# A conv-attention-recurrence kernel on one core: side steps moved to other slots of a hand-written order

## The chip, the cores and the metric
One Trainium2 chip, one of its cores. The metric is the device time of one execution in microseconds, median of three runs. The kernel before: 534.31 us (532.8 to 535.76).

## The reference, cut to what matters
The input x has 4 batches of 64 channels and 32 x 32 positions (1024 tokens). Three layers follow each other, all in float32:

```python
# L0: attention over positions, 32 inner channels, every position sees all
q, k, v = wq @ xf, wk @ xf, wv @ xf            # 32 x 1024 per batch
att = softmax(k^T q, axis=2)                   # 1024 x 1024
x = x + wo @ (att @ v)
# L1 attention: 8 heads of 64, causal
t = tokens(x)
h = layernorm(t)
scores = (h Wq)(h Wk)^T / 8, causal mask, softmax
t = t + concat(attn @ (h Wv)) @ Wo
# L1 FFN: projection, batch norm over all tokens, then a recurrence
Wx = batchnorm(layernorm(t) @ W^T) * gamma + beta
y_t = sigmoid(Wx_t + y_{t-1} @ V^T)            # over 1024 steps
t = t + y
```

## The kernel before, in words
The work before the recurrence is cut into items of 128 keys by 512 queries. A *unit* is one batch of the convolution layer's attention (units 0 to 3, 16 items each) or one pair of heads of one batch of the causal attention (units 4 to 19, four a batch, 18 items each; the two heads of the pair use the upper and lower 64 rows of the array). Item number and *slot* number are the same count: unit v of the causal attention begins at slot 64 + 18 (v - 4). Items of the two heads of a pair are done together, so in the causal attention the even slots carry them. I write "slot +6" for the sixth slot of whatever unit runs.

Every engine walks the same list of slots (`for g in range(FIRST_SLOT, LAST_SLOT)`, L705, L874, L1151, L1387) and puts in each slot what is due there. An engine executes its instructions in that order. In a slot of the causal attention

- TensorE (L705 to L731) does: the weighted sums of the items six slots back (`pe_sums`, L605), the side steps of this slot (`pe_aux`), the causal masks and the products for the row maxima of the *next* unit (`pe_max_masks` L487, `pe_maxes` L511), and the scores of this slot (`pe_scores`, L540).
- VectorE (L1151 to L1177) does: row maxima in their transposed form or outputs that are due (`dve_outputs`, L1013 and L1017), the two maxima over 512 columns (`dve_prep`, L942), after the last of a unit the reduction to row maxima (L948), the low part of a half's sums (`dve_sums`, L1031), the low parts of the other side steps (`dve_aux`, queries L999, keys L1003), LayerNorm statistics (`dve_norms`).
- ScalarE (L874 to L880) does: the copies of the side steps (queries L842, keys L848), the copy of a closed half's sums (`act_sums`, L860), the two exponentials of the slot (L810).
- GpSimd (L1387 to L1410) does: addition of outputs to the tokens (L1326), causal masks on the probabilities (L1312), the normalization itself (`pool_ln1`, `pool_ln3`).

A float32 value is kept as a high and a low fp16 part: ScalarE writes the high part as a cast out of PSUM, VectorE then the low part, and only after that the PSUM bank is released (`s_aux_used`).

The *side steps* (`AUXES`, L181) are listed with their slots. Queries of unit v (`queries`, two steps of 512) are made a unit and a half to two units ahead: slots -34 and -31 of unit v are slots +2 and +5 of unit v - 2. The sums of a half of 512 queries are closed in slot +10 (first half) and in slot +4 of the next unit (second half, slot 22); then ScalarE and VectorE split them (`s_sums`) and TensorE multiplies them by the value matrix (`outputs`, L664, L665, L667), one step for each head of the pair. `OUTPUT_SLOTS` gives the slots of these four steps: two for the first half, two for the second, of which the last fall in the next unit (27 is +9, 30 is +12). The transpose of the row maxima stands in slot +14 (L643). A unit makes the maxima for its successor in slots -6 to +10.

From slot 64 on (`RING_BEFORE`) every side step takes the same bank, L1489; before that four banks go round. `pe_aux` first waits for the release of the step that had the bank (`pe_wait_bank`, L462), and an outputs step also waits for `s_sums` (L660).

```python
        if _g < RING_BEFORE:
            _take_bank(_step, len(BANK_OF) % 4)
        else:
            _take_bank(_step, 2 if _step[0] == "aux" else _step[1] % 2)
```

The LayerNorms are by-work in the same slots: statistics on VectorE (`LN1_SLOT`, `LN3_SLOT`, `LAST_STATS_SLOT`), the start of the reciprocal root (`LN1_START_SLOT`), Newton steps and the normalization on GpSimd (`LN1_APPLY_SLOT`), transposes of the keys (`KEY_SLOTS`) and of the FFN input and its first product (`LN3_TRANSPOSE_SLOTS`, `WX_SLOTS`) as side steps. After the last slot come the rest of the FFN's input, the batch norm and the recurrence, solved by sweeps over all 1024 steps at once.

Of the kernel before, what the change touches and what calls it, by code (L numbers as in the profile page):

```python
# [85 lines left out]
PROJECTIONS = ((False, 0), (True, 0), (True, 1), (False, 1))  # L86
PROJECT_SLOTS = (-19, -17, -15, -10)
CONV_MAXT_SLOTS, CONV_VALUES_SLOT, CONV_VALUES_SLOT_0 = (-4, 4), -2, 2
QUERY_SLOTS = (-34, -31)
QUERY_SLOTS_1 = (-27, -25)  # L90
ATTN_MAXT_SLOT = -4
OUTPUT_SLOTS = (15, 17, 27, 30)
LAST_OUTPUT_SLOTS = (14, 17, 23, 24)
FIRST_SLOT = -12

LN1_GROUPS = ((0, 1), (1, 2), (2, B))
LN1_SLOT = (22, 62, 96)
LN1_PACE = (0, 1, 2)  # L100
LN1_START_SLOT = (22, 74, 127)
LN1_APPLY_SLOT = (23, 83, 144, 214)
KEY_SLOTS = ((32, 35), (89, 93), (157, 161), (227, 229))
MATRIX_SLOTS = (8, 10, 24, 26)
LN3_SLOT = (158, 230, 300)
LN3_PAIR_SLOT = 244
LN3_THIRD_SLOT = 316
LN3_TRANSPOSE_SLOTS = (257, 263)
WX_SLOTS = (265, 269)

LAST_STATS_SLOT = 353


def first_slot(v):
    return CONV_ITEMS * v if v < B else CONV_ITEMS * B + 2 * ATTN_ITEMS * (v - B)
# [36 lines left out]
def half_of(v, c, r):  # L152
    return v * NC + c if v < B else B * NC + (v - B) * 2 * NC + 2 * c + r
# [8 lines left out]
def output_slots(v):  # L162
    return [first_slot(v) + s for s in (OUTPUT_SLOTS if v < UNITS - 1 else LAST_OUTPUT_SLOTS)]

# [8 lines left out]
def prep_slots(v):  # L173
# [10 lines left out]
       for c, s in enumerate(CONV_MAXT_SLOTS)]  # L184
    + [(first_slot(v) + ATTN_MAXT_SLOT, 0, "max_transpose", v) for v in range(B, UNITS)]
    + [(first_slot(v) + s, 1, "project", 4 * v + k) for v in range(1, B) for k, s in enumerate(PROJECT_SLOTS)]
    + [(first_slot(v) + (CONV_VALUES_SLOT if v else CONV_VALUES_SLOT_0), 1, "conv_values", v) for v in range(B)]
    + [(first_slot(v) + s, 1, "queries", 2 * v + c) for v in range(B, UNITS)
       for c, s in enumerate(QUERY_SLOTS_1 if v == B else QUERY_SLOTS)]
    + [(g, 1, "outputs", 4 * (v - B) + k) for v in range(B, UNITS) for k, g in enumerate(output_slots(v))]  # L190
    + [(g, 2, "matrix", k) for k, g in enumerate(MATRIX_SLOTS)]
    + [(g, 3, "keys", 2 * b + c) for b in range(B) for c, g in enumerate(KEY_SLOTS[b])]
    + [(g, 4, "ln3_transpose", k) for k, g in enumerate(LN3_TRANSPOSE_SLOTS)]
    + [(g, 4, "wx", k) for k, g in enumerate(WX_SLOTS)]
)
# [32 lines left out]
def build(nc, x_cm, x_tm, conv_w, conv_vo, attn_w, ffn, gb, const, out):  # L228
# [5 lines left out]
    with ctx:  # L234
# [799 lines left out]
        def rsqrt_start(r, v):  # L1034
            return nc.vector.tensor_scalar(r.bitcast(i32), v.bitcast(i32), -0.5, 1597463007.0, ALU.mult, ALU.add)
# [13 lines left out]
        def dve_ln1_tiles(tiles):  # L1049
            for b, t in tiles:  # L1050
                ins = nc.vector.bn_stats(stats[:, b * NT + t, :], tok[:, (t * B + b) * C:(t * B + b + 1) * C])
            link(ins)
            for b, t in tiles:
                ins = nc.vector.bn_aggr(mv1[:, b * NT + t, :], stats[:, b * NT + t, :])
            link(ins)

        def dve_ln1_start(group):
            b0, b1 = LN1_GROUPS[group]
            cols = slice(b0 * NT, b1 * NT)
            link(nc.vector.tensor_scalar_add(var1[:, cols], mv1[:, cols, 1:2].rearrange("p t c -> p (t c)"), LN_EPS))  # L1060
            rsqrt_start(rstd1[:, cols], var1[:, cols]).then_inc(s_rstd1, 1)

        def dve_ln3_tile(b, t, first):
            if first:
                nc.vector.wait_ge(s_added, (B + (b + 1) * H) * NC)
            link(nc.vector.bn_stats(stats3[:, t, :], tok[:, (t * B + b) * C:(t * B + b + 1) * C]))
            link(nc.vector.bn_aggr(mv[:, t * B + b, :], stats3[:, t, :]))
# [4 lines left out]
        def ln3_rstd(step, b0, b1, t0=0, t1=NT, ready=None):  # L1072
            v, r, w = ln3_views(b0, b1, t0, t1)
            if step == 0:
                link(nc.vector.tensor_scalar_add(v, mv4[:, t0:t1, b0:b1, 1], LN_EPS))
                dve_rsqrt_start(r, v)
            else:
                dve_newton(r, v, w, ready if step == 3 else None)

        def ln3_views_of_half(k, b0, b1):  # L1080
            tiles = slice(k * TPC, (k + 1) * TPC)
            shape = [P, TPC, b1 - b0, C]
            x, y = (a[:].rearrange("p (t b c) -> p t b c", b=B, c=C)[:, tiles, b0:b1, :] for a in (tok, xh3))
            mean = mv4[:, tiles, b0:b1, 0:1].to_broadcast(shape)
            scale = rstd[:].rearrange("p (t b) -> p t b", b=B)[:, tiles, b0:b1].unsqueeze(3).to_broadcast(shape)
            return x, y, mean, scale

        def dve_norms(g):
            for group, (b0, b1) in enumerate(LN1_GROUPS):
                tiles = [(b, t) for b in range(b0, b1) for t in range(NT)]  # L1090
                if g == LN1_SLOT[group]:
                    nc.vector.wait_ge(s_added, b1 * NC)
                now = [tile for n, tile in enumerate(tiles) if g == LN1_SLOT[group] + n * LN1_PACE[group]]
                if now:
                    dve_ln1_tiles(now)
                if g == LN1_START_SLOT[group]:
                    dve_ln1_start(group)
            for b in range(B - 1):
                t, odd = divmod(g - LN3_SLOT[b], 2)
                if 0 <= t < NT and not odd:  # L1100
                    dve_ln3_tile(b, t, t == 0)
            for slot, b0, b1 in ((LN3_PAIR_SLOT, 0, 2), (LN3_THIRD_SLOT, 2, 3)):
                if g == slot:
                    v, r, _ = ln3_views(b0, b1, 0, NT)
                    link(nc.vector.tensor_scalar_add(v, mv4[:, :, b0:b1, 1], LN_EPS))
                    rsqrt_start(r, v).then_inc(s_rstd3, 1)
            if g == LAST_STATS_SLOT:
                nc.vector.wait_ge(s_added, half_of(UNITS - 1, 0, 1) + 1)
                last_stats(0)
            if 0 < g - LAST_STATS_SLOT <= 4:  # L1110
                ln3_rstd(g - LAST_STATS_SLOT - 1, B - 1, B, 0, TPC)
            if g == LAST_STATS_SLOT + 5:
                x, y, mean, scale = ln3_views_of_half(0, B - 1, B)
# [3 lines left out]
        def last_stats(c):  # L1117

            for t in range(c * TPC, (c + 1) * TPC):
                ins = nc.vector.bn_stats(stats3[:, t, :], tok[:, (t * B + B - 1) * C:(t + 1) * B * C])  # L1120
            link(ins)
            for t in range(c * TPC, (c + 1) * TPC):
                ins = nc.vector.bn_aggr(mv[:, t * B + B - 1, :], stats3[:, t, :])
            link(ins)
# [217 lines left out]
        def pool_ln1(b):  # L1342

            tiles = slice(b * NT, (b + 1) * NT)
            nc.gpsimd.wait_ge(s_rstd1, min(b, 2) + 1)
            if b < len(LN1_GROUPS):
                group = slice(LN1_GROUPS[b][0] * NT, LN1_GROUPS[b][1] * NT)
                pool_newton(rstd1[:, group], var1[:, group], nwt1[:, group])
            nc.gpsimd.wait_ge(s_added, (b + 1) * NC)
            if b >= 2:  # L1350
                nc.gpsimd.wait_ge(s_values, first_slot(B + (b - 1) * PAIRS))
            x, again = xh[b % 2][:, :, 0, :], xh[b % 2][:, :, 1, :]
            pool_link(nc.gpsimd.tensor_tensor(out=x, in0=tok3[:, :, b * C:(b + 1) * C],
                                              in1=mv1[:, tiles, 0:1].to_broadcast([P, NT, C]), op=ALU.subtract))
            pool_link(nc.gpsimd.tensor_tensor(out=x, in0=x,
                                              in1=rstd1[:, tiles].unsqueeze(2).to_broadcast([P, NT, C]), op=ALU.mult))
            pool_link(nc.gpsimd.memset(xh[b % 2][:, :, 0, 0:1], 1.0))
            pool_link(nc.gpsimd.tensor_copy(again, x))
            pool_link(nc.gpsimd.tensor_copy(xh_hi[b % 2][:], x))
            nc.gpsimd.tensor_tensor(out=xh_lo[b % 2][:], in0=x, in1=xh_hi[b % 2][:],  # L1360
                                    op=ALU.subtract).then_inc(s_xt, 1)
# [7 lines left out]
        def _(pool):  # L1369
# [17 lines left out]
            for g in range(0, LAST_SLOT):  # L1387
# [8 lines left out]
                for b in range(B):  # L1396
                    if g == LN1_APPLY_SLOT[b]:
                        pool_ln1(b)
                for n, slot in enumerate((LN3_PAIR_SLOT, LN3_THIRD_SLOT)):
                    if g == slot + 4:  # L1400
# [5 lines left out]
                for k in range(NC):  # L1406
                    if g == LN3_PAIR_SLOT + 8 + 4 * k:
                        pool_ln3(k, 0, 2, s_l3)
                    if g == LN3_THIRD_SLOT + 8 + 4 * k:
                        pool_ln3(k, 2, 3, s_l3t)  # L1410
# [140 lines left out]
```

## Time and profile before

| | |
|---|---|
| time, median of 3 runs | 534.31 us |
| the profiled execution | 534.31 us, span 532.3 us |
| TensorE busy | 474.3 us (89%) |
| VectorE busy | 396.4 us (74%) |
| ScalarE busy | 302.9 us (57%) |
| GpSimd busy | 210.6 us (40%) |
| mean granted TensorE clock | 0.962 |

How to read it: the span is from the first to the last instruction. Busy times of different engines lie beside each other. PE is TensorE (its matmuls), DVE is VectorE, ACT is ScalarE, POOL is GpSimd. The granted clock is a share of 2.4 GHz.

### The profile page before, as it was taken

What the parts mean: (1) busy time and instruction counts of PE and PEld (TensorE: products, weight loads), DVE (VectorE), ACT (ScalarE), POOL (GpSimd) and SP (SyncE); (2) the same over time, 40 slices, a digit from 0 to 9 for tenths busy, and PEclk for the clock granted to TensorE, in tenths of its full rate; (3) what the DMA queues carried; (4) which work ended last, traced back from release to release, by engine and by line L of the source; (5) the groups of instructions that cost most, each with busy time, mean ns of one, the idle gap of its engine ahead of it and who ended that gap; (6) DMA issues with size and microseconds to landing.
All of it is one profiled execution on the core that took longest, in us unless ns stands there. A gap on an engine that the chain in (4) does not pass through costs nothing.

```text
span 532.3 us, 12424 instructions
## 1 busy us (share of the span) xinstructions
PE 474.3 (89%) x4787; PEld 228.7 (43%) x4787; DVE 396.4 (74%) x912; ACT 302.9 (57%) x560; POOL 210.6 (40%) x359
## 2 busy tenths in 40 slices
PE   3789788899979999999999998999899999995784
PEld 1266555564334444444444443444344444433321
DVE  5878779778748988769877786987668797238756
ACT  3389777675535454645556555455546546552792
POOL 2967876551533132641313352155132316530003
PEclk9699999899989999999999999999999999996887
DMA  8300000000000000000000000000000000000002
GB/s 220 97 2 3 2 21 1 2 3 0 3 6 15 3 2 2 2 2 22 2 2 1 2 3 8 14 3 2 2 2 1 2 2 2 2 1 2 0 0 79
DMA packets 3721, 7.17 MB, mean 13 GB/s; under 512 B 1200, under 2 KB 1744, under 8 KB 3536
## 3 DMA queue, kind: packets, MB, share of 16 engines
q1 hardware_dynamic: 3216, 5.41, 3.9%
q10 hardware_dynamic: 448, 0.98, 0.7%
q8 instruction: 38, 0.62, 0.5%
q14 instruction: 19, 0.16, 0.1%
HBM read 4.15 MB, written 1.05 MB: 10 GB/s over the span
## 4 chain that ended last, share of the span: by engine, by line
PE 60%; DVE 25%; issue 6%; POOL 5%; ACT 3%; DMA 1%; DVEq 0%; SPq 0%; POOLq 0%; ACTq 0%
PE bank L605 18%; PE bank L540 13%; DVE attn_partial_max L942 9%; PE bank L511 6%; PE bank L487 4%; DVE conv_partial_max L936 3%; DVE queries_low L999 3%; PE bank L465 2%; PE bank L564 1%; PE bank L480 1%; PE bank L664 1%; PE bank L466 1%; PE bank L525 1%; PE bank L665 1%; PE bank L667 1%
## 5 line engine op out<-in xcount | busy, mean ns | idle before, releaser
L810 ACT ACTIVATE probs<-bank 128x512 f32<-128x512 f32 x352 | 195.6, 599 | 158.7 <-PE bank L540 144.6
L942 DVE TENSOR_REDUCE attn_partial_max<-bank 128x1 f32<-128x512 f32 (+2 forms) x288 | 185.3, 685 | 49.8 <-PE bank L511 48.3
L605 PE MATMUL bank<-probs,ln_out 128*64 128x512 f32 (+3 forms) x768 | 155.6, 506 | 0.0
L1312 POOL TENSOR_SCALAR_AFFINE_SELECT probs<-probs 128x256 f32<-128x256 f32 x128 | 49.9, 408 | 148.9 <-ACT probs L810 148.9
L1326 POOL TENSOR_TENSOR tokens<-scaled_outputs,tokens 128x256 f32<-128x256 f32 x71 | 51.7, 728 | 87.6 <-DVE scaled_outputs L1017 87.4
L605 PEld LDWEIGHTS bank<-probs,ln_out 128*64 128x64 f32 x768 | 42.5, 136 | 54.0 <-issue 36.5
L1304 POOL TENSOR_TENSOR probs_low<-probs,probs_high 128x512 f16<-128x512 f32 x48 | 54.9, 1159 | 22.6 <-ACT probs_high L814 22.2
L511 PE MATMUL bank<-attn_keys_high,queries_high 64*128 64x512 f16 (+3 forms) x384 | 57.2, 328 | 3.9 <-DVE attn_partial_max L942 2.3
L540 PE MATMUL bank<-queries_high,attn_keys_high 64*128 64x512 f16 (+3 forms) x384 | 56.8, 324 | 0.0
L540 PE MATMUL bank<-queries_high,attn_keys_low 64*128 64x512 f16 (+3 forms) x384 | 56.8, 324 | 0.0
L540 PE MATMUL bank<-queries_low,attn_keys_high 64*128 64x512 f16 (+3 forms) x384 | 56.7, 324 | 0.0
L936 DVE TENSOR_REDUCE conv_partial_max<-bank 128x1 f32<-128x512 f32 x64 | 42.8, 687 | 8.7 <-PE bank L480 7.9
L1017 DVE TENSOR_TENSOR scaled_outputs<-bank,reciprocal_denominators 128x256 f32<-128x256 f32 x72 | 30.6, 425 | 8.0 <-DVE reciprocal_denominators L1013 0.9
L664 PE MATMUL bank<-value_matrix_high,sums_high 64*128 64x65 f16 x256 | 30.3, 193 | 4.2 <-DVE sums_low L1031 2.5
L664 PEld LDWEIGHTS bank<-value_matrix_high,sums_high 64*128 64x128 f16 x256 | 23.6, 95 | 22.4 <-issue 14.3
L511 PEld LDWEIGHTS bank<-attn_keys_high,queries_high 64*128 64x128 f16 x384 | 18.2, 94 | 34.8 <-DVE attn_partial_max L942 29.5
L487 PE MATMUL bank<-identity_and_causal_mask 64*128 64x128 bf16 x512 | 29.4, 219 | 2.0 <-DVE attn_partial_max L942 1.9
L665 PE MATMUL bank<-value_matrix_low,sums_high 64*128 64x64 f16 x256 | 30.2, 191 | 0.0
L667 PE MATMUL bank<-value_matrix_high,sums_low 64*128 64x65 f16 x256 | 30.2, 192 | 0.0
L814 ACT ACTIVATE probs_high<-bank 128x512 f16<-128x512 f32 x48 | 29.5, 615 | 0.0
L487 PEld LDWEIGHTS bank<-identity_and_causal_mask 64*128 64x128 bf16 x512 | 15.9, 94 | 31.7 <-DVE attn_partial_max L942 17.8
L480 PE MATMUL bank<-conv_keys,queries_high 128*128 128x512 f16 x64 | 25.4, 421 | 3.4 <-DVE conv_value_matrix_low L986 2.7
(198 smaller groups left out, 754.8 us busy)
## 6 DMA issues: line engine op xcount, KB each, us to landing
x_channels<-in_x_cm SPq DMA_DIRECT2D x6, 256.0 KB, 8.2
tokens<-in_x_tm SPq DMA_DIRECT2D x1, 1024.0 KB, 11.9
out<-ln_channels SPq DMA_DIRECT2D x4, 256.0 KB, 2.0
attn_weights<-in_attn_w ACTq DMA_DIRECT2D x1, 512.0 KB, 8.2
attn_keys_split<-attn_keys_high SPq DMA_DIRECT2D x4, 128.0 KB, 2.3
attn_keys_split<-attn_keys_low SPq DMA_DIRECT2D x4, 128.0 KB, 2.3
queries_high<-minus_max_rows SPq DMA_DIRECT2D x32, 2.0 KB
x_channels<-in_x_cm ACTq DMA_DIRECT2D x2, 128.0 KB, 3.3
```

The source lines that it names most:

```text
L487: nc.tensor.matmul(blocks[r], masks[rows(r), half, 0, :], masks[rows(r), half, 1, :], start=opens and half == 0, stop=False, skip_group_ch ...
L511: last[r] = nc.tensor.matmul(prep_bank(m + r)[:, at * P:(at + tiles) * P], q[rows(r), t * P:(t + 1) * P], xs_hi[rows(r), b * N + j0 * P:b ...
L540: last[r] = nc.tensor.matmul(ST[(i + r) % ST_RING][:, at * P:(at + tiles) * P], keys[rows(r), b * N + j * P:b * N + (j + 1) * P], queries[ ...
L605: last[r] = nc.tensor.matmul(sums_bank(c)[rows(r), cols], x, p[:, (i + r) % ring, src], start=opens and n == 0, stop=n == len(products) - ...
L664: nc.tensor.matmul(o, hi, pr_hi[rows(r), h, :], start=True, stop=False, skip_group_check=True)
L665: nc.tensor.matmul(o[:, 0:C], hi, pr_lo[rows(r), h, :], start=False, stop=False, skip_group_check=True)
L810: ins = nc.scalar.activation(e32[:, i % E_RING, :], o[:], ACT.Exp, scale=scale)
L936: nc.vector.reduce_max(cmx[v % 2][:, t, part:part + 1], o[:], AX).then_inc(s_prep_used, 1)
L942: nc.vector.reduce_max(dst, o[:].rearrange("p (n w) -> p n w", n=n), AX).then_inc(s_prep_used, 1)
L1304: nc.gpsimd.tensor_tensor(out=p_lo[:, i % P_RING, :], in0=e32[:, i % E_RING, :], in1=p_hi[:, i % P_RING, :], op=ALU.subtract).then_inc(s_r ...
L1312: nc.gpsimd.affine_select(out=e, in_=e, pattern=[[0, 2], [1, P]], compare_op=ALU.is_ge, fill=0.0, base=0, channel_multiplier=-1).then_inc( ...
L1326: nc.gpsimd.tensor_tensor(out=dst, in0=scaled[:, half % S_RING, :, :], in1=dst, op=ALU.add).then_inc(s_added, 1)
```

## The change
Only the slots of steps move. Queries of later units go from slots +2 and +5 to +4 and +8, outputs of the first half from +15 and +17 to +12 and +16, those of the second half from +9 and +12 of the next unit to +6 and +10. The statistics, the start and the application of the first LayerNorm move by up to four slots for some batches, two of the key transposes, the statistics of the last LayerNorm, its first FFN products and the statistics of the last batch likewise. The functions that issue the steps are the same.

```diff
-QUERY_SLOTS = (-34, -31)
-QUERY_SLOTS_1 = (-27, -25)
-ATTN_MAXT_SLOT = -4
-OUTPUT_SLOTS = (15, 17, 27, 30)
-LAST_OUTPUT_SLOTS = (14, 17, 23, 24)
+QUERY_SLOTS, QUERY_SLOTS_1 = (-32, -28), (-27, -25)
+ATTN_MAXT_SLOT, OUTPUT_SLOTS, LAST_OUTPUT_SLOTS = -4, (12, 16, 24, 28), (12, 14, 24, 25)
...
-LN1_SLOT = (22, 62, 96)
-LN1_PACE = (0, 1, 2)
-LN1_START_SLOT = (22, 74, 127)
-LN1_APPLY_SLOT = (23, 83, 144, 214)
-KEY_SLOTS = ((32, 35), (89, 93), (157, 161), (227, 229))
+LN1_SLOT, LN1_PACE = (22, 66, 96), (0, 1, 2)
+LN1_START_SLOT = (22, 75, 129)
+LN1_APPLY_SLOT = (23, 80, 144, 216)
+KEY_SLOTS = ((32, 34), (89, 93), (157, 161), (227, 231))
 MATRIX_SLOTS = (8, 10, 24, 26)
-LN3_SLOT = (158, 230, 300)
-LN3_PAIR_SLOT = 244
-LN3_THIRD_SLOT = 316
-LN3_TRANSPOSE_SLOTS = (257, 263)
-WX_SLOTS = (265, 269)
-
-LAST_STATS_SLOT = 353
+LN3_SLOT = (153, 225, 297)
+LN3_PAIR_SLOT = 243
+LN3_THIRD_SLOT = 315
+LN3_TRANSPOSE_SLOTS, WX_SLOTS = (257, 263), (261, 267)
+
+LAST_STATS_SLOT = 349
```

## Rows read from the trace of the kernel before

**Rows 1.** Busy time by stretch (us from:to, length, engines, PEclk granted clock).

```profile
160.65:434.32 273.67, 264.67 (x2778) 118.03 (x2776) 216.13 (x483) 148.73 (x273) 89.88 (x184) 1.00 0.02 4
295.45:317.12 21.67, 21.53 (x232) 9.57 (x230) 16.54 (x34) 12.03 (x23) 10.50 (x18) 1.00 0.01 2
317.12:342.29 25.17, 22.84 (x240) 10.42 (x238) 18.90 (x44) 13.14 (x25) 5.86 (x12) 1.00 0.05 12
150.31:153.72 3.41, 3.41 (x28) 1.66 (x26) 2.00 (x4) 0.74 (x3) 0.09 (x1) 0.50 0.00 0
```

**Rows 2.** Waits of TensorE's matmuls, 122 to 456 us: total us, times, longest.

```profile
PE bank L685 <- POOL ln_out_low L1360: 3.5, 1, 3.5
PE bank L685 <- DVE queries_low L999: 2.6, 2, 1.3
PE bank L511 <- DVE attn_partial_max L942: 2.3, 5, 0.6
PE bank L487 <- DVE attn_partial_max L942: 1.9, 5, 0.5
PE bank L694 <- DVE queries_low L999: 1.3, 1, 1.3
```

**Rows 3.** Timeline of TensorE in unit 12 (start, us, what, count).

```profile
304.51 1.08 PE L605 MATMUL bank<-probs,ln_out 128*64 128x384 f32 x8
305.53 0.39 PE L511 MATMUL bank<-attn_keys_high,queries_high 64*128 64x512 f16 x2
...
306.51 0.39 PE L465 MATMUL bank<-attn_keys_split,qk_matrix_high 128*128 128x512 f16 x1
...
307.04 1.08 PE L605 MATMUL bank<-probs,ln_out 128*64 128x512 f32 x4
...
311.56 1.08 PE L605 MATMUL bank<-probs,ln_out 128*64 128x256 f32 x8
...
313.65 1.08 PE L605 MATMUL bank<-probs,ln_out 128*64 128x512 f32 x4
314.66 0.20 PE L664 MATMUL bank<-value_matrix_high,sums_high 64*128 64x65 f16 x1
...
316.11 1.08 PE L605 MATMUL bank<-probs,ln_out 128*64 128x512 f32 x4
```

**Rows 4.** Timeline of VectorE in unit 12.

```profile
305.17 0.68 DVE L999 TENSOR_TENSOR queries_low<-bank,queries_high 128x512 f16<-128x512 f32 x1
305.95 1.29 DVE L942 TENSOR_REDUCE attn_partial_max<-bank 128x1 f32<-128x512 f32 x2
...
313.11 1.29 DVE L942 TENSOR_REDUCE attn_partial_max<-bank 128x1 f32<-128x512 f32 x2 [0.54 <-PE bank L511]
...
314.63 0.68 DVE L1031 TENSOR_TENSOR sums_low<-bank,sums_high 128x512 f16<-128x512 f32 x1
...
315.52 0.42 DVE L1017 TENSOR_TENSOR scaled_outputs<-bank,reciprocal_denominators 128x256 f32<-128x256 f32 x1
```

**Rows 5.** Timeline of ScalarE in unit 12.

```profile
303.42 0.60 ACT L842 ACTIVATE queries_high<-bank 128x512 f16<-128x512 f32 x1 [0.46 <-PE bank L466]
...
305.67 0.60 ACT L860 ACTIVATE sums_high<-bank 128x512 f16<-128x512 f32 x1
```

**Rows 6.** Timeline of TensorE at the key transposes of unit 13.

```profile
325.89 0.39 PE L465 MATMUL bank<-attn_keys_split,qk_matrix_high 128*128 128x512 f16 x1 [0.80 <-DVE attn_keys_low L1003]
...
329.02 0.66 PE L685 MATMUL bank<-constants,ln_out 128*128 128x128 f32 x4 [1.32 <-DVE queries_low L999]
329.61 1.08 PE L605 MATMUL bank<-probs,ln_out 128*64 128x384 f32 x8
```

**Rows 7.** Timelines of ScalarE and VectorE behind the last sums.

```profile
478.46 0.60 ACT L860 ACTIVATE sums_high<-bank 128x512 f16<-128x512 f32 x1 [2.05 <-PE bank L605]
...
480.06 0.69 DVE L1031 TENSOR_TENSOR sums_low<-bank,sums_high 128x512 f16<-128x512 f32 x1
...
484.37 0.42 DVE L1115 TENSOR_TENSOR ln_tokens<-ln_tokens,ln_rstd 128x256 f32<-128x256 f32 x1
```

## The prediction

> **What bounds the kernel now.** I read the busy time by stretch first [rows 1], taken between two transposes of the row maxima, which stand once in every attention unit. The reader is to see in it that a plain unit of 21.67 us keeps TensorE busy for 21.53 us and VectorE for 16.54 us at a granted clock of 1.00. Twelve units, numbers 6 to 17, take 273.67 us together, half of the run. In that stretch the time is the length of TensorE's queue: a step that is only moved gains nothing, and a step at which TensorE waits costs what it waits. Then I read the waits of TensorE [rows 2]: in the whole attention part they are few, 3.5 us at the transposes of keys that wait for GpSimd, 2.6 us at two key transposes that wait for the low part of a query projection, 2.3 us at maxima. Then the timeline of one plain unit, number 12, engine by engine [rows 3 to 5], and two places in it where one side step stands close behind another [rows 6].
>
> Two rules of the code decide the rest. From slot 64 on all side steps (query projection, outputs, transposes) share one PSUM bank, so each waits until VectorE or ScalarE has released what the one before it left. And VectorE takes, in each slot, outputs first, then the two maxima, then the row maxima, then the low part of the sums, then that of the queries.
>
> **The change, part by part.** No instruction is added or removed. First, what the moves cost by themselves: a query projection in front of the next sums lengthens a slot by 0.53 us (306.51 to 307.04, [rows 3]); between sums and maxima I give it the same. Outputs take twelve small matmuls, about 0.36 us: the slot with them lasts 313.65 to 316.11, 2.46 us, against 2.09 for the one before (311.56 to 313.65). The change of place alone I take as 0, with 0.1 us a unit to either side.
>
> Now the waits. I write times from the start of the sums in slot +4 of a unit, as row 304.51 is one. In the old order slot +4 holds sums, maxima, scores, and the projection behind them; the next sums start at 2.53.
>
> *Slot +6.* In the new order the projection stands in slot +4 ahead of the maxima: sums 0 to 1.02, the projection's matmuls start at 1.02, those of the maxima 0.53 later, 1.55 to 1.95. VectorE starts its maxima 0.03 us after those matmuls end (305.53 and 0.39 against 305.95, [rows 4]), so 1.98 to 3.27 (1.29 for two). ScalarE copies the projection and then the sums, 0.60 us each; the first copy follows the end of its matmuls, some 0.6 us after their start [rows 5], so the two are done by 2.9, inside the maxima. Then VectorE makes the sums' low part, 0.68 us, to 3.95, and the queries' low part, 0.68 us, to 4.63 [rows 4]. Slot +6 starts its own sums at 2.53, and 1.01 us later, at 3.54, TensorE now has outputs (until now at +9). They need the bank that the queries' low part releases: with about 0.1 us from VectorE to TensorE they start at 4.74. TensorE waits 1.20 us, and behind it stand the maxima and scores of +6, which VectorE and ScalarE then lack. [Rows 6] show such a wait as it is today: the key transposes at 329.02 stand right behind a projection and wait 1.32 us for its low part.
>
> *Slot +10.* After the wait VectorE does the outputs to 6.02 and the maxima of +6 to 7.24. Slot +8 starts at 6.07 and has the second projection: start 7.09, maxima 7.62 to 8.01, VectorE's maxima 8.04 to 9.33, queries' low part to 10.01, seen by TensorE at 10.12. The sums of +10 start at 8.60, and the outputs behind them would start at 9.62: 0.50 us of waiting.
>
> *Slot +12.* Today VectorE's maxima of slot +10 start at 313.11 and the sums' low part runs 314.63 to 315.31, while TensorE stands at outputs at 314.66 [rows 3, 4]. Those outputs belong to an earlier half; from now on the outputs in slot +12 are of the half whose sums closed in slot +10, and need exactly that low part. As the trace stands this is 315.31 plus 0.11 less 314.66, 0.76 us. In the new order VectorE has in slot +10 also outputs ahead of its maxima: outputs start at 10.12, end 0.54 later, reciprocal and scaling take it to 11.40 (315.52 and 0.42 are 1.28 after 314.66), maxima to 12.62, row maxima 0.23, low part to 13.53. TensorE is at the outputs at 12.57 and sees it at 13.64: 1.07 us.
>
> *Slots +14 to +2* follow without a wait but 0.03 us. Together a plain unit has 2.80 us of waits where it has 0.21 today (the maxima of slot +8, behind the low part of the projection in +5; five such waits make the 2.3 us in [rows 2], others hide under the weight loads). Its length is 21.67 - 0.21 + 2.80 = 24.26 us. Units in which VectorE also gathers LayerNorm statistics are longer than plain ones today; in the new order the statistics fit into the waits, so I give them 24.26 too. The lower bound for the three waits together is 0.76 us a unit (the one that the trace shows of itself), the upper bound 3.3 us (0.17 us more in each of three outputs on VectorE).
>
> *Units with transposes.* Four key transposes, two LayerNorm-3 transposes and two FFN products stay in the stretch, at about 0.59 us of TensorE each (329.02 to the sums behind it at 329.61, [rows 6]), 4.7 us. What moves is who stands behind whom. Today two key transposes and one FFN product wait 1.32 us each behind a projection. New: keys at 157 and 161 have a projection in the next slot, which waits for their low part (today 0.80 us at 325.89 [rows 6]; I take 1.0 and 0.9), keys at 231 stand behind the projection at 230 and its sums' low part (1.8 us more than the plain unit has), the FFN product at 267 likewise with 1.3. Sum 5.0 us. So the twelve units take 12 x 24.26 + 4.7 + 5.0 = 300.8 us against 273.67: **+27.1**.
>
> *Unit 5.* GpSimd's LayerNorm of batch 1 moves from slot 83 to 80. Today TensorE waits 3.5 us for it [rows 2]. Starting earlier would save up to 3.5 us, but GpSimd now does it ahead of the causal mask of slot 82, whose probabilities the sums of slot 88 need, so most of it becomes a wait one slot earlier. The new waits at +6 vanish under it, those at +10 and +12 stay. Value -0.6, bounds -3.5 and +1.5.
>
> *Units 4 and 18.* Unit 4 has only the wait at +12 (0.76, less 0.21): +0.6. Unit 18 has no projections: at +6 it waits for the sums' low part alone, 0.74, and at +12 1.07: +1.8.
>
> *Unit 19 and the tail.* The statistics of the last batch's first half move from slot 353 to 349, with the Newton steps and the normalization behind them. Today the low part of the last sums starts at 480.06 though ScalarE's copy ended at 479.06, as the Newton step stood ahead of it: 1.0 us. The two normalization passes, the second 0.42 us at 484.37, stand ahead of the last addition [rows 7]: 0.8 more. TensorE has no maxima here and waits for nothing else. -1.9, bounds -3 and 0.
>
> *Convolution part.* There the projections move by a few slots and the ring has four banks; I take 0, bounds -1.5 and +1.5, since no wait of this sort is among those of [rows 2].
>
> **Sum.** 27.1 - 0.6 + 0.6 + 1.8 - 1.9 = +27.0 us. The profiled execution took 534.31 us with a span of 532.3, and it is also the median of the three, so the forecast is 561.3 us, 5.1% slower.
>
> **Rivals.**
> *Faster.* The moves take away the waits of today, and VectorE releases the bank before TensorE gets there. The mechanism would be that the steps in even slots let VectorE run ahead of the dates I have drawn. Gained would be 3.5 + 2.6 + 1.3 at transposes, 0.8 behind keys, 2.3 + 1.9 at maxima, 1.9 in the tail, some 14 to 15 us: 520 us. It decides from where the new waits are under 1 us a unit. Against it: the low part of the sums ends at 315.31 on the old dates already, behind TensorE's 314.66, and nothing in the change puts it earlier. 5%.
> *Half the waits.* If the waits of +6 and +10 are mostly not there (the queries' low part done between the two maxima dates, or outputs held back less), what stays is 0.76 to 1.07 at +12 and a little: 1.4 us a unit, +12 us, 546 us. For it: ScalarE's copies are early. Against it: VectorE's order is fixed, its maxima come first. 11%.
> *Nothing to be measured,* 534 us: new waits and removed ones cancel. This needs 1 us a unit, below what the +12 wait alone takes. 2%.
> *The clock falls.* [Rows 1] show a stretch of 3.41 us at clock 0.50, the 1.2 GHz level, that began about 1.2 us after TensorE had stood still for 3.5 us before the keys of unit 5; in it work goes at half speed, so each such stretch costs 1.7 us. If the three waits of a unit brought one stretch in each of 14 units, it would be +24 us: 585 us. Against it: units with waits of 1.32 us and 0.80 us (317.12 to 342.29, [rows 1]) kept 1.00. 4%. The Trainium skill (TensorE: Matmul & The Clock Gate, A second HAM failure mode: psum-queue depth-cycling) tells of kernels where frequent short idle gaps at PSUM banks make the clock swing between its two levels; by that rule this rival would be the forecast, by the trace it is not.
>
> **Chances and range.** Forecast 78%, the others 5, 11, 2 and 4. The range is 547 to 572: its lower end lies just above the half-waits case, its upper one is 3.3 us of waits in place of 2.8 in fourteen units (+7) and the upper bounds of unit 5 and the convolution part. A measurement of this kernel can tell about 0.5% from no change: faster 0.05, within it 0.03, slower 0.92.
>
> **What would show it.** In the profile after: the waits of TensorE list outputs (L664) behind the low parts of queries (L999) and of sums (L1031), 13 to 15 times each, at about 1.2, 0.5 and 1.1 us; the distance between two transposes of row maxima is 24.3 us in a plain unit, with TensorE still busy for 21.5; the tail from the last sums on is 1 to 2 us shorter. Wrong would be the forecast if L664 shows no wait, if a plain unit stays at 21.5 to 22 us, or if the granted clock in it is below 1.00.

## The result, and the profile after

The changed kernel takes 561.65 us (median of 4 runs, 559.98 to 562.24) against 533.55 us: ratio 1.052, 95% interval 1.047 to 1.057. The forecast was 561.3 us. The profiled execution took 564.71 us with a span of 562.8 us, 3 us above the median, so the differences read from its trace add up to 30.5 us and not to 28.

The stretches, again from one transpose of row maxima to the next, with their length, busy times and granted clock:

```profile
130.40:161.31 30.91, 24.53 (x239) 11.31 (x237) 17.89 (x36) 12.89 (x25) 12.76 (x30) 0.94 0.04 10
161.31:464.62 303.31, 271.24 (x2779) 121.32 (x2777) 216.13 (x487) 147.16 (x273) 90.06 (x184) 0.98 0.01 3
285.19:309.14 23.95, 21.70 (x232) 9.73 (x230) 16.60 (x34) 11.91 (x23) 5.98 (x12) 1.00 0.01 1
333.09:362.60 29.51, 25.99 (x240) 11.54 (x238) 20.12 (x50) 13.00 (x25) 5.99 (x12) 0.88 0.05 10
347.80:354.62 6.82, 6.64 (x36) 2.56 (x36) 3.13 (x10) 1.68 (x3) 0.72 (x1) 0.50 0.18 38
387.32:416.49 29.17, 25.92 (x238) 11.08 (x238) 18.01 (x37) 13.41 (x25) 5.99 (x12) 0.94 0.01 2
402.60:405.60 3.00, 3.00 (x19) 1.06 (x20) 0.75 (x2) 0.60 (x1) 0.00 (x0) 0.50 0.00 0
464.62:486.59 21.97, 20.34 (x222) 9.38 (x220) 14.87 (x34) 10.92 (x21) 10.89 (x28) 1.00 0.01 2
486.59:562.80 76.21, 57.86 (x354) 24.65 (x352) 41.91 (x128) 43.01 (x79) 12.86 (x21) 0.87 0.04 14
```

The third row is a plain unit, number 11 (unit 12, from 309.14 to 333.09, has the same 23.95 us): 23.95 us where [rows 1] have 21.67, with TensorE busy 21.70 us (21.53 before) and VectorE 16.60 (16.54). The work is the same, 2.3 us more of TensorE's time are now waiting. The first row is unit 5, the second units 6 to 17: 303.31 against 273.67 us. The fourth is unit 13 with two key transposes, the fifth a spell in it at clock 0.50, the 1.2 GHz level. The sixth is unit 15, with one LayerNorm-3 transpose and both FFN products, the seventh the inside of a second such spell. The last two are unit 18 and the tail.

The waits of TensorE's matmuls from 118 to 490 us (total, times, longest), which answer to [rows 2]. All lines of this kernel's build function carry numbers 5 lower than before: L659 is the outputs, L1026 the sums' low part, L994 that of the queries.

```profile
PE bank L659 <- DVE sums_low L1026: 15.4, 15, 1.4
PE bank L659 <- DVE queries_low L994: 13.7, 23, 1.0
PE bank L600 <- POOL probs L1307: 4.5, 1, 4.5
PE bank L460 <- DVE attn_keys_low L998: 2.1, 3, 0.8
PE bank L680 <- DVE queries_low L994: 2.0, 1, 2.0
PE bank L689 <- DVE queries_low L994: 1.9, 1, 1.9
PE bank L506 <- DVE attn_partial_max L937: 0.6, 2, 0.3
```

The first two rows are nearly the whole loss: 38 waits, 29.1 us. The last row shows what the change took away at the maxima (2.3 us before). Three places of unit 12 on TensorE's timeline, at slots +6, +10 and +12, in brackets the idle time before and its cause:

```profile
317.36 1.08 PE L600 MATMUL bank<-probs,ln_out 128*64 128x384 f32 x8
...
319.89 1.08 PE L600 MATMUL bank<-probs,ln_out 128*64 128x512 f32 x4
321.88 0.20 PE L659 MATMUL bank<-value_matrix_high,sums_high 64*128 64x65 f16 x1 [0.91 <-DVE queries_low L994]
...
327.12 0.20 PE L659 MATMUL bank<-value_matrix_high,sums_high 64*128 64x65 f16 x1 [0.32 <-DVE queries_low L994]
...
330.66 0.19 PE L659 MATMUL bank<-value_matrix_high,sums_high 64*128 64x65 f16 x1 [1.01 <-DVE sums_low L1026]
```

and VectorE beside it, answering to [rows 4]:

```profile
319.34 1.29 DVE L937 TENSOR_REDUCE attn_partial_max<-bank 128x1 f32<-128x512 f32 x2 [1.24 <-PE bank L506]
320.54 0.68 DVE L1026 TENSOR_TENSOR sums_low<-bank,sums_high 128x512 f16<-128x512 f32 x1
321.14 0.68 DVE L994 TENSOR_TENSOR queries_low<-bank,queries_high 128x512 f16<-128x512 f32 x1
...
326.38 0.68 DVE L994 TENSOR_TENSOR queries_low<-bank,queries_high 128x512 f16<-128x512 f32 x1
...
329.83 0.68 DVE L1026 TENSOR_TENSOR sums_low<-bank,sums_high 128x512 f16<-128x512 f32 x1
```

Each wait ends just behind the end of one VectorE instruction: at +6 321.14 + 0.68 = 321.82 and 321.88, at +10 327.06 and 327.12, 0.06 us each, and at +12 330.51 and 330.66, 0.15 us. VectorE itself did not become busier; it was asked earlier.

### The profile page after: what moved, and what is told of

Same layout as the page of the kernel before. It is cut to its first block, busy times and chain, and to the rows that moved or that the text cites. A ratio compares the mean times of both kernels' runs of the same rounds, so it can differ in the third digit from the quotient of the medians.

```text
span 562.8 us, 12422 instructions
## 1 busy us (share of the span) xinstructions
PE 479.1 (85%) x4787; PEld 231.8 (41%) x4787; DVE 395.0 (70%) x912; ACT 300.8 (53%) x560; POOL 210.4 (37%) x359
## 4 chain that ended last, share of the span: by engine, by line
PE 57%; DVE 31%; POOL 4%; issue 4%; ACT 2%; DMA 1%; DVEq 0%; SPq 0%; POOLq 0%; ACTq 0%
PE bank L600 16%; PE bank L535 11%; DVE attn_partial_max L937 11%; PE bank L506 6%; DVE conv_partial_max L931 3%; DVE queries_low L994 3%; DVE sums_low L1026 3%; PE bank L659 3%; PE bank L482 3%; PE bank L460 2%; PE bank L461 2%; DVE scaled_outputs L1012 2%; PE bank L559 2%; PE bank L662 1%; PE bank L475 1%
## 5 line engine op out<-in xcount | busy, mean ns | idle before, releaser
L600 PE MATMUL bank<-probs,ln_out 128*64 128x512 f32 (+3 forms) x768 | 157.7, 511 | 4.6 <-POOL probs L1307 4.5
L506 PE MATMUL bank<-attn_keys_high,queries_high 64*128 64x512 f16 (+3 forms) x384 | 61.2, 330 | 1.9 <-DVE values_low L990 0.7
L535 PE MATMUL bank<-queries_high,attn_keys_high 64*128 64x512 f16 (+3 forms) x384 | 61.2, 327 | 0.0
L535 PE MATMUL bank<-queries_high,attn_keys_low 64*128 64x512 f16 (+3 forms) x384 | 60.9, 325 | 0.0
L535 PE MATMUL bank<-queries_low,attn_keys_high 64*128 64x512 f16 (+3 forms) x384 | 60.9, 325 | 0.0
L659 PE MATMUL bank<-value_matrix_high,sums_high 64*128 64x65 f16 x256 | 30.8, 195 | 33.4 <-DVE sums_low L1026 17.8
L659 PEld LDWEIGHTS bank<-value_matrix_high,sums_high 64*128 64x128 f16 x256 | 23.2, 95 | 81.3 <-issue 47.2
L1008 DVE RECIPROCAL reciprocal_denominators<-bank 128x4 f32<-128x4 f32 x72 | 13.1, 182 | 52.4 <-PE bank L662 49.8
L506 PEld LDWEIGHTS bank<-attn_keys_high,queries_high 64*128 64x128 f16 x384 | 21.7, 94 | 28.6 <-DVE attn_partial_max L937 16.5
L482 PE MATMUL bank<-identity_and_causal_mask 64*128 64x128 bf16 x512 | 31.9, 218 | 0.0
L660 PE MATMUL bank<-value_matrix_low,sums_high 64*128 64x64 f16 x256 | 30.5, 192 | 0.0
L837 ACT ACTIVATE queries_high<-bank 128x512 f16<-128x512 f32 x32 | 19.2, 599 | 18.2 <-PE bank L461 18.2
```

The costliest lines, as they stand in the source:

```text
L482: nc.tensor.matmul(blocks[r], masks[rows(r), half, 0, :], masks[rows(r), half, 1, :], start=opens and half == 0, stop=False, skip_group_ch ...
L506: last[r] = nc.tensor.matmul(prep_bank(m + r)[:, at * P:(at + tiles) * P], q[rows(r), t * P:(t + 1) * P], xs_hi[rows(r), b * N + j0 * P:b ...
L535: last[r] = nc.tensor.matmul(ST[(i + r) % ST_RING][:, at * P:(at + tiles) * P], keys[rows(r), b * N + j * P:b * N + (j + 1) * P], queries[ ...
L600: last[r] = nc.tensor.matmul(sums_bank(c)[rows(r), cols], x, p[:, (i + r) % ring, src], start=opens and n == 0, stop=n == len(products) - ...
L659: nc.tensor.matmul(o, hi, pr_hi[rows(r), h, :], start=True, stop=False, skip_group_check=True)
```

## The experiments

The theory: from slot 64 on a side step must find the one bank released, and an outputs step its sums split; both are done by VectorE behind its two maxima, so a step placed in the very next even slot waits. The rivals: the moved normalization, key and statistics steps carry the loss; or TensorE would wait at the next step anyway.

All times below are medians, ratios are to the kernel before with 95% intervals. "Plain unit" is unit 12 of the profile, here from its first sums to those of the next unit.

### The two lines alone

```diff
# on the kernel before
-QUERY_SLOTS = (-34, -31)
+QUERY_SLOTS = (-32, -28)
-OUTPUT_SLOTS = (15, 17, 27, 30)
+OUTPUT_SLOTS = (12, 16, 24, 28)
```

> The kernel before with two of its constants changed: QUERY_SLOTS to (-32, -28) and OUTPUT_SLOTS to (12, 16, 24, 28); normalization, key and tail slots as before. Theory (the loss is the waits of the side steps behind low parts on VectorE, at slots +6, +10 and +12): the whole loss of the full change is here, and what the full change gained elsewhere (the 3.3 us ahead of slot 72 and 1.3 us in the tail by its trace) is missing, so 561 to 566 us, with 15 or 16 waits of L664 behind L1031 of about 1.1 us and 23 or so behind L999. Rival (the moved normalization, key and statistics steps carry the loss): 534 to 545 us.

Measured 558.51 us, ratio 1.050 (1.043 to 1.056), plain unit 23.96 us; the outputs wait 15 times for sums and 26 times for queries, 14.8 and 16.4 us. So the two constants make 25 of the 28 us. The time is 2.5 us below the expected range, as I had counted gains of the other edits that they do not bring (below). Unit 13 is 26.2 us here against 29.5 us in the full change.

### The two lines undone

```diff
# on the changed kernel
-QUERY_SLOTS, QUERY_SLOTS_1 = (-32, -28), (-27, -25)
+QUERY_SLOTS, QUERY_SLOTS_1 = (-34, -31), (-27, -25)
# and OUTPUT_SLOTS back to (15, 17, 27, 30)
```

> The changed kernel with QUERY_SLOTS back at (-34, -31) and OUTPUT_SLOTS back at (15, 17, 27, 30); all its other new slots stay. Theory: no wait behind the low parts in plain units, a plain unit at 21.67 us again; what remains of the change gains 3.3 us ahead of slot 72 and 1.3 us in the tail and loses about 1 us at key transposes and FFN product that now share slots with a projection, so 529 to 532 us. Rival (the rest carries the loss): 550 us or more.

Measured 538.81 us, ratio 1.011 (1.006 to 1.015). The plain unit is back at 21.68 us, as the theory has it. But the whole is 7 us above the upper end of what I expected: the other new slots cost something of their own beside the old ones, and the gain ahead of slot 72, which I had put at 3.3 us, was 1.0 in this execution. Its waits show it:

```profile
PE bank L600 <- POOL probs L1307: 3.7, 1, 3.7
PE bank L680 <- DVE queries_low L994: 3.2, 2, 1.8
...
PE bank L689 <- DVE queries_low L994: 1.9, 1, 1.9
PE bank L689 <- DVE scaled_outputs L1012: 1.0, 1, 1.0
```

The FFN product at 261 (L689) now shares a slot with an outputs step and waits 1.0 us for its bank, that at 267 and the keys at 231 share one with a projection (1.9 and 1.8 us, where the steps of before had 1.3), and the last unit's outputs at +12 share one with those of unit 18 (slot +12 of unit 19 takes 3.46 us against 2.12). Waits are not all of it: unit 15 takes 28.85 us against 25.69, and 1.5 us of these 3.2 are longer waits. Behind the wait of 1.9 us the granted clock stood at 0.50 from about 381.7 to 385.0 us, which is about the other half.

### One outputs step from +12 to +13

```diff
# on the changed kernel
-OUTPUT_SLOTS = (12, 16, 24, 28)
+OUTPUT_SLOTS = (13, 16, 24, 28)
```

> The changed kernel with one number changed: the first outputs step of a half stands at +13, behind the maxima and scores of +12, in place of +12. Theory: the wait of 1.07 us behind the sums' low part goes in 15 units (16 us if nothing takes its place). But VectorE then makes those outputs behind the maxima of +12, and the transpose of the row maxima at +14 needs their bank: about 0.45 us of new wait, and 0.16 us at the masks of +12. So about 0.46 us a unit is saved, 7 us: 552 to 557 us. Rival (the wait at +12 is no cause, TensorE would wait at the next step in any case): no change, 560 to 563 us. If nothing takes the wait's place: 545 us.

Measured 556.76 us, ratio 1.044 (1.038 to 1.051): within the range, 5 us less than the changed kernel, not 16. In the attention part two of the outputs' 15 waits for sums are left, both in unit 18 and 0.7 us together, and a new one is in the list:

```profile
PE bank L659 <- DVE queries_low L994: 13.8, 23, 1.0
PE bank L600 <- POOL probs L1307: 4.5, 1, 4.5
PE bank L638 <- DVE scaled_outputs L1012: 4.0, 7, 1.1
```

L638 is the transpose of the row maxima at +14. It now stands one slot behind the outputs, and waits for the same bank. In the plain unit slot +12 falls from 3.52 to 2.61 us and slot +14 rises from 2.41 to 2.61, 23.24 us in all. The wait was a real cause. What its removal gives back goes in part into the next step: 0.2 of 0.91 us in the plain unit, all of it in unit 6, where VectorE also gathers statistics and slot +14 takes 3.57 us in place of 2.45.

### The projections alone back

```diff
# on the changed kernel
-QUERY_SLOTS, ... = (-32, -28), ...
+QUERY_SLOTS, ... = (-34, -31), ...
```

> The changed kernel with QUERY_SLOTS alone back at (-34, -31), that is +2 and +5. Theory: the outputs at +6 still stand behind a projection's low part, but one that ends at 4.39 in place of 4.63 us of slot +4, so about 0.75 to 0.95 us of waiting there in place of 0.97; none at +10 (0.38 today); 1.07 at +12 stays. About 0.5 us a unit less, and a little more at key transposes: 553 to 558 us. Rival (the place of the projections, not that of the outputs, carries the loss): below 540 us.

Measured 558.94 us, ratio 1.047 (1.042 to 1.052), plain unit 23.79 us: less gained than the 0.5 us a unit expected, and the median is 1 us above the range. TensorE's timeline of unit 12 tells why:

```profile
323.78 0.20 PE L659 MATMUL bank<-value_matrix_high,sums_high 64*128 64x65 f16 x1 [0.84 <-DVE queries_low L994]
326.40 0.39 PE L506 MATMUL bank<-attn_keys_high,queries_high 64*128 64x512 f16 x2 [0.21 <-DVE attn_partial_max L937]
331.92 0.19 PE L659 MATMUL bank<-value_matrix_high,sums_high 64*128 64x65 f16 x1 [1.02 <-DVE sums_low L1026]
```

The wait at +10 (0.32) is gone as expected. But with the outputs at +6 late, VectorE's maxima of +6 are late too, and the maxima of +8 wait for them: I had left that out. Not the place of projections alone, but each pair of neighbours counts.

### The projections alone moved

```diff
# on the kernel before
-QUERY_SLOTS = (-34, -31)
+QUERY_SLOTS = (-32, -28)
```

> The kernel before with QUERY_SLOTS alone at (-32, -28), that is +4 and +8; outputs stay at +9, +12, +15, +17. Theory (a side step waits for the low part of the one before it, because both have one bank): the outputs at +9 now stand right behind the projection at +8, whose low part ends about 4.0 us into slot +8 while TensorE is there at 2.4: 1.6 us of waiting in slot +8, nothing at +6, +10 or +12; a plain unit 23.0 to 23.2 us, 549 to 556 us in all. Rival (the loss belongs to the places of the outputs): 531 to 536 us.

Measured 547.31 us, ratio 1.027 (1.020 to 1.034), plain unit 22.98 us: 2 us below the range's lower end, and the mechanism as expected. (This and the next are medians of two runs.) There is one wait in the plain unit, and it is where the sums have long been split and only the bank is missing:

```profile
321.35 0.20 PE L664 MATMUL bank<-value_matrix_high,sums_high 64*128 64x65 f16 x1 [1.33 <-DVE queries_low L999]
```

1.33 us at +9 for the 1.6 expected; thirteen of them make 17.5 us.

### The low part of the queries twice

```diff
# on the changed kernel, VectorE's step for queries
+        nc.vector.tensor_tensor(out=spare[v % 2][:], in0=bank[:], in1=q_hi[...][:, cols], op=ALU.subtract)
         nc.vector.tensor_tensor(out=q_lo[...][:, cols], in0=bank[:], in1=q_hi[...][:, cols],
                                 op=ALU.subtract).then_inc(s_aux_used, 1)
# and two spare tiles; [...] is cut
```

> The changed kernel, with each low part of a query projection preceded by one more VectorE subtraction of the same size (0.68 us) into a spare tile. Theory: what TensorE waits for at +6 and +10 is VectorE's end of that low part in program order, so both waits grow by 0.68 us (slot +6 from 3.31 to about 4.0, slot +10 from 2.84 to about 3.5 us in a plain unit), +12 stays at 3.5; a plain unit 25.3 us, and with the key and FFN steps behind a projection 578 to 583 us in all. Rival (the waits come from ScalarE's copies or from TensorE's own length, VectorE has 7 us to spare in a unit): 561 to 566 us.

Measured 579.49 us, ratio 1.087 (1.080 to 1.095), 17.8 us more than the changed kernel. Unit 12:

```profile
333.13 0.20 PE L660 MATMUL bank<-value_matrix_high,sums_high 64*128 64x65 f16 x1 [1.51 <-DVE queries_low L996]
338.98 0.20 PE L660 MATMUL bank<-value_matrix_high,sums_high 64*128 64x65 f16 x1 [0.91 <-DVE queries_low L996]
342.51 0.19 PE L660 MATMUL bank<-value_matrix_high,sums_high 64*128 64x65 f16 x1 [1.02 <-DVE sums_low L1028]
```

The waits go from 0.91 and 0.32 to 1.51 and 0.91, by 0.60 each, and that of +12 stays. VectorE is busy 17.79 of 25.15 us in that unit. An engine with 7 us to spare in 25 sets the time, through one release. No run gave a side step a bank of its own, so what more banks would bring is not shown.

### The first LayerNorm earlier, in GpSimd's gap

```diff
# on the kernel before
-LN1_APPLY_SLOT = (23, 83, 144, 214)
+LN1_APPLY_SLOT = (23, 76, 144, 214)
```

> The kernel before with the application of the first LayerNorm of batch 1 at slot 76 in place of 83, into the slots +5 to +15 in which GpSimd has no causal masks to make. Theory (in slots 80 and 83 alike GpSimd's 8.3 us stand ahead of a mask or of the key transposes, whence the 3.5 us wait of the kernel before and the 4.5 us of the changed one): the wait goes, unit 5 falls from 28.7 to about 23.5 us, the spell at the 1.2 GHz level behind it with it: 527.5 to 530 us. Rival (the key transposes wait for something else, as the release of their bank): 532 us or more.

Measured 527.47 us, ratio 0.989 (0.983 to 0.995). The time lies at the lower end of the range. Unit 5 falls from 28.7 to 24.8 us, 1.3 us short of what I expected, and its granted clock is 1.00 in place of 0.94. The gap was narrower than I had written: the item of slot +14 has a causal mask too, and its probabilities are what the sums of the next unit's slot +2 need (slot 84 here). GpSimd began its Newton steps only at 130.36 us, when VectorE's start of the reciprocal root (slot 74) was there, and reached that mask at 138.62:

```profile
138.62 1.12 POOL L1312 TENSOR_SCALAR_AFFINE_SELECT probs<-probs 128x256 f32<-128x256 f32 x3
139.09 1.08 PE L605 MATMUL bank<-probs,ln_out 128*64 128x512 f32 x4 [1.26 <-POOL probs L1312]
```

### Side steps spaced out

```diff
# on the kernel before
-LN1_APPLY_SLOT = (23, 83, 144, 214)
-KEY_SLOTS = ((32, 35), (89, 93), (157, 161), (227, 229))
-WX_SLOTS = (265, 269)
-LAST_OUTPUT_SLOTS = (14, 17, 23, 24)
-LAST_STATS_SLOT = 353
+LN1_APPLY_SLOT = (23, 76, 144, 214)
+KEY_SLOTS = ((32, 35), (89, 93), (161, 165), (227, 233))
+WX_SLOTS = (269, 287)
+LAST_OUTPUT_SLOTS = (14, 16, 23, 24)
+LAST_STATS_SLOT = 350
```

> The kernel before with LayerNorm of batch 1 at 76, key transposes at 161 and 165 and at 227 and 233, FFN products at 269 and 287, the last unit's outputs at +14 and +16 and the statistics of the last batch at 350. Theory: every side step is kept two slots or a step without a low part behind the release of the bank: 5 us from unit 5, 0.5 from unit 9, 1.3 from unit 13, 2.0 from unit 15, 1.5 in the tail: 522 to 526 us. Rival (waits taken away in one place come back in the next, VectorE being near full): 530 us or more.

Measured 527.50 us, ratio 0.989 (0.984 to 0.994), no better than the LayerNorm alone. Against that kernel its units are shorter by 0.6 (units 9 and 10), 1.6 (13) and 2.4 us (15) and longer by 0.85 (16), which now has an FFN product. Two things took this back in the profiled executions. Unit 4's transpose comes 1.6 us later, for no reason that is shown. And the tail is 1.5 us longer: statistics at 350 do not come sooner, for they wait for GpSimd's addition, but all of the Newton steps now stand ahead of the low part of the last sums.

```profile
471.85 0.61 DVE L1120 BATCH_NORM_STATS2 ln_stats<-tokens 128x6 f32<-128x64 f32 x4 [2.55 <-POOL tokens L1326]
...
475.93 0.68 DVE L1031 TENSOR_TENSOR sums_low<-bank,sums_high 128x512 f16<-128x512 f32 x1
```

ScalarE's copy had ended at 472.93 there; 3.0 us passed until the low part, against 1.0 in [rows 7].

### The same, mended

```diff
# on the kernel before: keys and FFN products as in the last, and
-LN1_START_SLOT = (22, 74, 127)
-LN1_APPLY_SLOT = (23, 83, 144, 214)
-LAST_OUTPUT_SLOTS = (14, 17, 23, 24)
-LAST_STATS_SLOT = 353
+LN1_START_SLOT = (22, 71, 127)
+LN1_APPLY_SLOT = (23, 72, 144, 214)
+LAST_OUTPUT_SLOTS = (12, 14, 23, 24)
+LAST_STATS_SLOT = 349
# outputs of unit 18's second half at (24, 28); in one of the two kernels
# also the projections of unit 5 at (-32, -28)
```

> The kernel before with: the start of batch 1's LayerNorm at 71 and its application at 72; key transposes at 161, 165, 227, 233; FFN products at 269 and 287; unit 5's projections at -32 and -28 (slots 50 and 54, ahead of the one-bank rule); unit 18's second outputs at +6 and +10 of unit 19, where VectorE has no maxima; the last unit's outputs at +12 and +14 and the last statistics at 349, as in the changed kernel. Theory: unit 5 at 23.5 us without the 1.3 us that was left with 76 (5.2 us gained), 0.6, 1.5 and 1.6 us at key and FFN steps, 1.4 in the tail, 2 ahead of slot 72: 521 to 524 us. Rival (the gains of single steps come back as waits elsewhere): 526 us or more.

> The same without the move of unit 5's projections (slots 48 and 51 as before). Theory: 2 us more than with it, as the kernels with the projections at 50 and 54 reached slot 72 at 120.8 to 123.5 us and those with 48 and 51 at 123.1 to 125.2: 523 to 526 us. Rival (that difference is chance of the clock's spells): the same time as with it, within 1 us.

Measured 524.26 us (ratio 0.982, 0.979 to 0.985) with unit 5's projections moved, just above its range, and 523.39 us (0.983, 0.980 to 0.986) without, in its range. Both are faster than both kernels, by 1.7 to 1.8% against the kernel before. Unit 5 is at 23.5 us as expected, without a wait for GpSimd. The other edits came together, so their shares are not shown one by one. The move of unit 5's projections does nothing that can be told: my reading of the times at which kernels reach slot 72 was chance.

## Why the prediction was right, and where it was not

*What bounds it, moves cost nothing.* Held. TensorE's busy time in a plain unit moved by 0.17 us.

*Slot +6, 1.20 us: measured 0.91.* The mechanism held, as the timeline above, the kernel with the projections alone and the one with the low part twice show. The term was too large because I laid VectorE's instructions end to end by their durations. On VectorE one starts before the last has ended by the record: from 319.34 to 320.54 is 1.20 us for two maxima that are written as 1.29, and 320.54 to 321.14 is 0.60 for an instruction of 0.68. The doubled low part added 0.60 us to each wait, not the 0.68 that I had written. With 1.20 and 0.60 the low part ends at 4.46 and not 4.63. And it took 0.06 us from its end to TensorE, not 0.11. The last 0.07 us is that TensorE reached the outputs a little later than drawn, 3.61 us behind the start of slot +4 and not 3.54.

*Slot +10, 0.50: measured 0.32,* for the same reason. *Slot +12, 1.07: measured 1.01.*

*Plain unit, 24.26: measured 23.95.* In units that also gather statistics the waits swallow nearly all of them, as said: 24.0 to 24.3 us.

*Units with transposes, +5.0 us of waits.* Twelve units were forecast at 300.8 us and took 303.31, though plain ones were 0.3 us shorter each. The missing part is in units 13 and 15. An FFN product I had priced like a transpose, 0.59 us. It takes 1.06:

```profile
391.29 1.12 PE L689 MATMUL bank<-ln_channels,ffn_weights 128*128 128x512 f32 x2
392.35 1.08 PE L600 MATMUL bank<-probs,ln_out 128*64 128x512 f32 x4
...
401.64 0.70 PE L689 MATMUL bank<-ln_channels,ffn_weights 128*128 128x512 f32 x1 [1.92 <-DVE queries_low L994]
```

Slot +16 of unit 14, which now holds the first product, takes 3.63 us against 2.57 in other units, with no wait in it. The trace of the kernel before had this price (slot +6 of unit 15, 379.75 to 382.79, is 3.04 us against 1.98), so the term was 0.9 us short for the two. The wait of the second product, 1.92 us in place of the 0.91 us of a plain unit's outputs, added 1.0 us, where I had 1.3. The rest is the clock. In unit 15 it fell to the 1.2 GHz level at about 402.3 us, right behind that wait, for some 3.4 us; work went at half speed, 1.7 us (an estimate from the length). In unit 13, which by my terms is 24.26 + 1.2 + 1.8 = 27.3 us, it fell for 6.8 us, 1.3 us behind the wait of 2.0 us at the keys, and the unit took 29.51 us; in the kernel with outputs at +13, with the same key slots and no such spell there, it took 26.6, where its plain units are 0.7 us shorter. So the clock rival was not the outcome, as plain units kept 1.00, but pieces of it, some 4 us in all, stood in this execution, which also lies 3 us above the median.

*Unit 5, -0.6: measured +2.2 (28.67 to 30.91), outside its bounds.* This step failed in its sign. I had taken that GpSimd's LayerNorm, three slots earlier, would shift the wait and leave a little; it made it 4.5 us in place of 3.5, at the sums of slot 88. The waits at the keys and outputs behind it are 1.1 us longer than before. The kernel with the two lines alone, where the application is at 83, has unit 5 at 28.6 us: there the new wait at +6 (0.91 us) costs nothing, as GpSimd's shrinks from 3.5 to 2.0, as I had said. What I had weighed wrongly is the mask of slot 82. GpSimd began the LayerNorm at 136.32, right behind the masks of slot 80, and its 8.3 us stood ahead of the mask of slot 82, which came at 145.25 and let the sums go at 145.71. GpSimd's masks stand in slots +0, +2, +4, +14 and +16; the free place is from +5 to +13.

*Units 4 and 18, +0.6 and +1.8.* Unit 18: 21.97 against 20.48, +1.5. The wait at +12 of unit 4 is there, 1.45 us where I had 0.76. Yet at the transpose in unit 4 the changed kernel is at 130.40 in place of 131.98 us, 1.6 less where I had 0.6 more, as slot 72 was reached 3.3 us sooner; the work up to there I had put at 0 with bounds of 1.5. It is not shown what does that; in the twelve kernels profiled slot 72 is reached between 120.8 and 125.5 us, with a mean granted clock of 0.94 to 0.99 up to there that does not follow these times (0.99 in the one that came at 125.2), and the test of one suspect came out empty.

*Tail, -1.9: measured -1.3.* By half another way than I had it. The wait ahead of the last low part did not go: 511.73 against ScalarE's end at 510.85, 0.9 us. What went are the two passes ahead of the last addition.

```profile
510.92 0.43 DVE L1109 TENSOR_TENSOR ln_tokens<-tokens,ln_mean_var 128x256 f32<-128x256 f32 x1
511.38 0.42 DVE L1110 TENSOR_TENSOR ln_tokens<-ln_tokens,ln_rstd 128x256 f32<-128x256 f32 x1
511.73 0.68 DVE L1026 TENSOR_TENSOR sums_low<-bank,sums_high 128x512 f16<-128x512 f32 x1
```

The statistics waited for GpSimd's addition, so Newton steps and passes ran up to the last low part.

So the mechanism was right: the three waits, where they stand and what ends them, are 29 of some 30 us. That the total is within 0.4 us of the forecast is luck: terms drawn too high (some 3.7 us in plain units, 2.2 in unit 4) and terms drawn too low (2.8 in unit 5, some 4 for the clock, 0.9 for the FFN products, 0.6 in the tail) left the profiled execution 3.5 us above the forecast, and the median happens to lie 3 us below that execution.

## What to carry to other kernels

Where steps share a bank in a hand-written order, the price of a place is read off the engine that releases the bank: write its program order down, step by step from start to start, and compare its date with that of the next user. An engine with a quarter of its time free can still set the pace in that way. Each step is priced from its own row: one transpose step is no price for a product. And a step of many microseconds on a side engine belongs where that engine has nothing to deliver; moving it three slots from one bad place to another changed a wait from 3.5 to 4.5 us, moving it eleven slots took it away.

## What the runs showed of the hardware that was not expected

Back to back on VectorE, instructions over 128 x 512 elements start 0.60 us apart though each is recorded with 0.68 us. Plain units with three waits of 0.3 to 1.0 us each kept a granted clock of 1.00. Spells at 0.50 stood behind some of the longer waits and not behind others: one of 6.8 us behind 2.0 us in unit 13 of the changed kernel, and none in that unit of the kernel with outputs at +13 behind the same wait; one of some 3.4 us behind 1.85 to 1.92 us in unit 15 of three kernels, and none there behind 1.85 us with the projections back or behind 2.5 us with the low part twice (mean clock of that unit 1.00 in both). From these runs the clock cannot be foretold by the length of a wait.
